# Seven more products without use on TensorE, ahead of the keys of image block 2

## The diff under test

Two further `busy` products stand before `attend(1, 1)`, the fourth attention product, and five further ones between it and the keys of block 2. The three `busy` near the end of the list only get other numbers. The rest of the diff is the same list broken into lines elsewhere.

```diff
-            run(turn, 1, 0, 2); busy(21); busy(22); attend(1, 0); busy(23); busy(24); busy(25); attend(1, 1); busy(26)
-            busy(27); run(keys, 2, 0, 2); values(2); run(back, 2, 0, 8); run(scores, 2, 0, 2); values(3)
+            run(turn, 1, 0, 2); busy(21); busy(22); attend(1, 0); busy(23); busy(24); busy(25); busy(26); busy(27)
+            attend(1, 1); busy(28); busy(29); busy(30); busy(31); busy(32); busy(33); busy(34); run(keys, 2, 0, 2)
+            values(2); run(back, 2, 0, 8); run(scores, 2, 0, 2); values(3); run(scores, 3, 0, 2)
...
-            busy(28); busy(29); busy(30); run(mlp, 7)
+            run(out_product, 6); run(mlp, 5); run(out_product, 7, 0, 3); run(mlp, 6); out_product(7, 3); busy(35)
+            busy(36); busy(37); run(mlp, 7)
```

More of the change, by code:

```diff
@@ L516, in _ @@
             busy(15); attend(0, 0); busy(16); busy(17); values(1); attend(0, 1); busy(18); busy(19); busy(20)
-            run(turn, 1, 0, 2); busy(21); busy(22); attend(1, 0); busy(23); busy(24); busy(25); attend(1, 1); busy(26)
-            busy(27); run(keys, 2, 0, 2); values(2); run(back, 2, 0, 8); run(scores, 2, 0, 2); values(3)
-            run(scores, 3, 0, 2); run(out_product, 0, 0, 2); run(turn, 2, 0, 2); out_product(0, 2); attend(2, 1)
-            out_product(0, 3); run(out_product, 1, 0, 2); attend(2, 0); run(turn, 3, 0, 2); out_product(1, 2)
@@ L521, in _ @@
[L521 to L530, removed]
@@ L531, in _ @@
-            busy(28); busy(29); busy(30); run(mlp, 7)
+            run(turn, 1, 0, 2); busy(21); busy(22); attend(1, 0); busy(23); busy(24); busy(25); busy(26); busy(27)
+            attend(1, 1); busy(28); busy(29); busy(30); busy(31); busy(32); busy(33); busy(34); run(keys, 2, 0, 2)
+            values(2); run(back, 2, 0, 8); run(scores, 2, 0, 2); values(3); run(scores, 3, 0, 2)
+            run(out_product, 0, 0, 2); run(turn, 2, 0, 2); out_product(0, 2); attend(2, 1); out_product(0, 3)
+            run(out_product, 1, 0, 2); attend(2, 0); run(turn, 3, 0, 2); out_product(1, 2); mlp(0, 0); attend(3, 1)
@@ new lines, in _ @@
+            mlp(0, 1); attend(3, 0); mlp(0, 2); out_product(1, 3); mlp(0, 3); run(keys, 3, 0, 2); back(3, 0)
+            run(mlp, 1, 0, 2); run(back, 3, 1, 3); mlp(1, 2); run(back, 3, 3, 8); run(scores, 4, 0, 2); mlp(1, 3)
+            values(4); run(out_product, 2, 0, 3); scores(5, 0); turn(4, 0); out_product(2, 3); turn(4, 1)
+            scores(5, 1); out_product(3, 0); attend(4, 1); values(5); run(out_product, 3, 1, 4); attend(4, 0)
+            turn(5, 0); mlp(2, 0); attend(5, 0); turn(5, 1); run(mlp, 2, 1, 3); attend(5, 1); mlp(2, 3)
@@ new lines, in _ @@
+            run(keys, 4, 0, 2); run(back, 4, 0, 3); run(mlp, 3, 0, 3); run(back, 4, 3, 8); run(scores, 6, 0, 2)
+            values(6); run(scores, 7, 0, 2); run(turn, 6, 0, 2); values(7); out_product(4, 0); attend(6, 1)
+            out_product(4, 1); attend(6, 0); turn(7, 0); mlp(3, 3); turn(7, 1); attend(7, 0)
+            run(out_product, 4, 2, 4); out_product(5, 0); attend(7, 1); run(out_product, 5, 1, 4); run(mlp, 4)
+            run(out_product, 6); run(mlp, 5); run(out_product, 7, 0, 3); run(mlp, 6); out_product(7, 3); busy(35)
```

## The computation

```python
out = batchnorm(x, bn1_g, bn1_b, bn1_m, bn1_v)         # x: (128, 512, 14, 14)
qkv = dsconv(out, w_qkv_dw, w_qkv_pw)                  # 3x3 per channel, then 512 -> 1536
q, k, v = jnp.split(qkv, 3, axis=1)
k = bilinear_to_7(k)
v = bilinear_to_7(v)
attn = jnp.einsum('bhid,bhjd->bhij', q, k)             # 4 heads, 196 queries, 49 keys
attn = jax.nn.softmax((attn + bias) * SCALE, axis=-1)
o = jnp.einsum('bhij,bhjd->bhid', attn, v)
out = dsconv(o, w_out_dw, w_out_pw) + x
residue = out
out = jax.nn.relu(batchnorm(out, bn2_g, bn2_b, bn2_m, bn2_v))
out = jnp.einsum('bchw,oc->bohw', out, w_mlp)
return out + residue
```

## Where the time went without the edit

| | us |
|---|---|
| time, median of 3 runs | 337.61 (337.56 to 337.72) |
| the profiled execution's own time | 338.36 |
| its span, slowest core (core 3) | 336.6 |
| PE / DVE / POOL / ACT busy in it | 316.0 / 273.4 / 228.4 / 193.8 |
| the 62 records of `busy` (31 products, two records each), one record | 0.492 (median) |

### Its profile

One profiled execution on the slowest core, in us unless ns is written; L12 is line 12 of the kernel. 1 busy time (PEld: TensorE's weight loads), 2 busy tenths in 40 slices (PEclk: granted clock), 3 DMA queues, 4 the chain that ended last, 5 costly groups with the idle time before them and its releaser, 6 DMA issues.

```text
span 336.6 us, 4947 instructions; the slowest of 8 cores (332.5 to 336.6 us)
## 1 busy us (share of the span) xinstructions
PE 316.0 (94%) x1730; PEld 277.1 (82%) x1730; DVE 273.4 (81%) x354; ACT 193.8 (58%) x345; POOL 228.4 (68%) x218
## 2 busy tenths in 40 slices
PE   5999989976999998979999999999999999999996
PEld 2559977534989897868899988989988999999976
DVE  4999979999699998999999999899951399980212
ACT  4477375651675379567664676766244766756230
POOL 6488717898316748999435979856479286988450
PEclk9999999998799999999999999999999999999999
DMA  7996100330103500041830200000330112423322
GB/s 175 226 308 202 53 20 1 79 54 27 48 0 74 142 3 1 0 121 48 215 120 0 74 24 2 2 0 24 104 113 26 48 43 59 132 58 95 97 72 95
DMA packets 17464, 25.14 MB, mean 75 GB/s; under 512 B 5694, under 2 KB 14112, under 8 KB 17184
## 3 DMA queue, kind: packets, MB, share of 16 engines
q1 hardware_dynamic: 17440, 24.82, 26.8%
HBM read 18.40 MB, written 6.42 MB: 74 GB/s over the span
## 4 chain that ended last, share of the span: by engine, by line
PE 58%; DVE 18%; POOL 11%; ACT 5%; issue 5%; DMA 1%; POOLq 0%; SPq 0%; ACTq 0%; DVEq 0%
PE mm_ps L486 21%; DVE conv_ps L840 15%; PE att_ps L450 9%; PE mm_ps L402 7%; PE mm_ps L433 7%; PE mm_ps L417 4%; PE mm_ps L386 4%; PE mm_ps L363 3%; DVE y_stage L840 2%; POOL y_stage L938 2%; PE att_ps L474 2%; POOL h_lo L979 1%; POOL res L974 1%; POOL o_lo L955 1%; DMA res<-x 1%
## 5 line engine op out<-in xcount | busy, mean ns | idle before, releaser
L840 DVE SCALAR_TENSOR_TENSOR conv_ps<-o_pad,par,conv_ps 128x784 f32<-128x784 f32 (+1 forms) x140 | 110.1, 869 | 14.7 <-ACT conv_ps L647 14.2
L840 DVE SCALAR_TENSOR_TENSOR conv_ps<-x_pad,par,conv_ps 128x784 f32<-128x784 f32 x84 | 80.5, 1026 | 1.5 <-ACT conv_ps L639 1.5
L486 PE MATMUL mm_ps<-h_hi,wm_hi 128*128 128x392 f32 x128 | 45.4, 354 | 2.2 <-ACT z_sb L747 1.2
L486 PE MATMUL mm_ps<-o_hi,wo_hi 128*128 128x392 f32 x128 | 44.9, 351 | 0.6 <-POOL o_lo L955 0.3
L450 PE MATMUL att_ps<-a_sb,y_sb 128*98 128x196 f32 x256 | 44.4, 330 | 0.9 <-ACT a_sb L692 0.9
L974 POOL TENSOR_TENSOR res<-z_sb,res 128x392 f32<-128x392 f32 x32 | 32.7, 1026 | 17.3 <-ACT z_sb L728 12.9
L486 PE MATMUL mm_ps<-h_hi,wm_lo 128*128 128x392 f32 x128 | 43.7, 341 | 0.0
L486 PE MATMUL mm_ps<-o_lo,wo_hi 128*128 128x392 f32 x128 | 43.6, 341 | 0.0
L486 PE MATMUL mm_ps<-o_hi,wo_lo 128*128 128x392 f32 x128 | 43.6, 340 | 0.0
L486 PE MATMUL mm_ps<-h_lo,wm_hi 128*128 128x392 f32 x128 | 43.6, 340 | 0.0
L450 PEld LDWEIGHTS att_ps<-a_sb,y_sb 128*98 128x98 f32 x256 | 41.8, 165 | 2.1 <-ACT a_sb L692 1.6
(11 more groups left out here) (83 smaller groups left out, 628.1 us busy)
## 6 DMA issues: line engine op xcount, KB each, us to landing
res<-x SPq DMA_DIRECT2D x32, 196.0 KB, 3.6
out<-res SPq DMA_DIRECT2D x32, 196.0 KB, 2.1
x_in<-x SPq DMA_DIRECT2D x12, 392.0 KB, 5.2
x_in<-x SPq DMA_DIRECT2D x8, 196.0 KB, 4.9
wk<-w_k SPq DMA_DIRECT2D x1, 1024.0 KB, 8.5
res<-w_v SPq DMA_DIRECT2D x4, 256.0 KB, 7.1
res<-w_out SPq DMA_DIRECT2D x4, 256.0 KB, 5.7
wq<-w_q SPq DMA_DIRECT2D x1, 1024.0 KB, 8.7
```

Of the source, the lines that this page charges most:

```text
L486: last = nc.tensor.matmul(to[:, 0:PAIR], w[name][:, at:at + P], r(s), start=(s == 0 and m == 0), stop=(s == T - 1 and m == 2))
L840: nc.vector.scalar_tensor_tensor(out=dst, in0=inner(pad, images, dy, dx, r0, rows), scalar=taps[:, 9 * t + step:9 * t + step + 1], in1=acc ...
```

## Timing with the edit

New time over old: 0.9937, so faster.

| | before | after |
|---|---|---|
| time, median | 337.67 us (337.56 to 337.84, 4 runs) | 335.71 us (335.39 to 336.21, 4 runs) |
| the profiled execution's own time | 338.36 us | 335.39 us |
| its slowest core | 336.6 us | 333.6 us |

The ratio is 0.9937, 95% interval 0.9922 to 0.9952: 2.0 us faster by the medians. The two profiled executions are 2.97 us apart. The lines of the kernel's own steps behind the change carry numbers one higher than before.

What follows compares the result with a forecast made beforehand. GpSimd sets the start of the last keys, TensorE their end, and VectorE waits behind them. 3.4 - 0.2, capped by VectorE's 3.06, gave about 3.0 us gained; forecast 334.4 us, range 333.5 to 336.3.

Steps and rivals of the forecast that it cites:

- The rests cost the clock, and filling them keeps it: TensorE on core 3 runs at 0.50 after idling 2.01 and 2.95 us; with no long idle stretch, clock stays 1.00.
- The added work lies in time that was idle: Seven products add 4.9 us: two fill 1.4 of the 2.01 us rest, five take 3.5; keys 0.2 us late at worst.
- The keys are on the path, capped by VectorE's wait of 3.06 us: ScalarE takes block 2's keys before writing the next first tap, for which VectorE idled 3.06 us; this caps the gain.
- Little is given back later: VectorE paces the stretch after the keys, so little of the gain was expected to be given back; no size given.
- The sum: 3.4 - 0.2, capped at about 3.0 us, taken off the median: Keys 3.4 us shorter, less 0.2 us late start, capped by VectorE's 3.06 us idle: about 3.0 us gained.
- The 3.4: 26 records of keys on TensorE, 7.57 us at half clock, would take 26 x 0.16 = 4.2 us: 3.4 us less.
- The cap of 3.06: VectorE's idle time on core 3 until the next first tap came, 3.06 us, as upper limit of the gain.
- The term of 3.0: Expected total gain of about 3.0 us: 3.4 - 0.2, capped by VectorE's idle 3.06 us.
- the forecast slowest core of 333.4: Cores 0, 2, 3 and 6 had spans of 335.9 to 336.6 us; the slowest should fall to about 333.4.
- The rival: Clock falls anyway, five products take 7.0 us, keys start 3.5 us late and run slowly: about 341 us; slower 0.06.

## Looking back

### Why the prediction was right, and where its sum was off

The main cause of the gain: before the change TensorE rested for 2.95 us until the fourth channel tile for the keys of block 2 was there, and on four of eight cores (0, 2, 3 and 6) its granted clock was 0.50 in 82 to 86 us. 26 records of the keys took 7.57 us there. With five products in that rest and two in the one before, every core had a clock of 1.00 in the keys, their 26 weight loads took 4.28 us in place of 7.27, VectorE's idle time of 3.06 us behind them was gone, and the slowest core's span fell from 336.6 to 333.6 us. The median time went from 337.67 to 335.71 us.

The runs that separate the causes were made on two other chips. There some or all of the cores were granted only 0.81 of the clock for long stretches; on the second of these chips cores 0 to 3 were not (mean clock 0.988 to 1.000), and they are called undisturbed here.

Point by point:

- *The rests cost the clock, and filling them keeps it.* Right. With only the two products ahead of the fourth attention product, the clock still fell in the keys on three of four undisturbed cores (0.57 to 0.59 in 82 to 86 us) and on 13 of the 16 cores traced on both chips; with only the five in the rest of 2.95 us it fell in the keys on none of 16. The rest does not bring the fall each time: before the change core 7 kept 1.00 behind the same 2.95 us. The Trainium skill, "TensorE: Matmul & The Clock Gate", section "What's actually happening", has the rule: "the default state is throttled, and activity releases the throttle." By that rule the products of no use buy the higher level with activity alone; the trace agrees, 0.50 before and 1.00 after in the same 4 us.
- *The added work lies in time that was idle.* Right. The prediction had the products at 0.70 us each and the keys at worst 0.2 us late. The seven that now stand between the attention product and the keys took 4.85 us, 0.69 each, and the fourth tile's weights began loading 0.05 us after the tile was there.
- *The keys are on the path, capped by VectorE's wait of 3.06 us.* Right. With five more products put between the two halves of the keys, so that the second half came 3.3 us late at full clock, VectorE waited 3.38 us and the four undisturbed cores took 3.2 us more in the mean than with the five products alone (2.8 and 3.0 on the two that had no fall of the clock anywhere).
- *Little is given back later.* Right. Before the change, VectorE's step behind the keys began 3.09 us later on core 3, where the clock fell, than on core 7, where it did not, and its last softmax step still 3.05 us later. The two profiled executions, 338.36 and 335.39 us, are 2.97 us apart.
- *The sum: 3.4 - 0.2, capped at about 3.0 us, taken off the median.* Mis-sized; by the medians the gain is 1.96 us (337.67 to 335.71), and the time lay inside the forecast range because that was wide (333.5 to 336.3 us).
  - The 3.4 set the length of the 26 records at half clock (7.57 us) against 26 steps from one record to the next (4.2 us). Like with like, it is 7.57 against the 4.58 us that core 7 took for the same records, 3.0 us, or 7.27 against 4.28 us by the weight loads. The cap of 3.06 hid this.
  - The term of 3.0 was read on core 3 of one execution, whose own time of 338.36 was 0.75 us above the median of 337.61 from which it was subtracted. In that execution time and slowest span are 1.76 us apart, and in the four after it 1.7 to 1.8; so the median of 337.61 answers, by estimate, to a slowest core of some 335.85, not 336.6.
  - The steps do not give the forecast of 334.4 us either: 337.61 - 3.0 is 334.6, and the forecast slowest core of 333.4 with those 1.76 us is 335.2, much nearer to what was measured.
  - The slowest core after was not at 333.4 but at 333.6, 333.8, 334.2 and 334.5 us in the four executions. The one of 333.6, in the profiled execution, had a fall to 0.62 at 126 to 130 us. What made single cores reach 333.8 to 334.5 in the other three, at a mean clock of 0.999 or 1.000, stays open: those have no trace. 335.85 less the middle of the four, 334.0, is 1.85, near the 1.96 measured.

The rival, that the clock falls all the same and the added products only make the keys late, did not happen in the full change. Half of it did with the five alone: on one undisturbed core a fall behind the rest of 2.10 us stretched the products ahead of the keys by 6.22 - 4.85 = 1.4 us, and the core took 334.3 us where its neighbour without the fall took 332.9. It happened on 6 of the 16 cores traced, and on none of the 24 that also had the two products ahead of the attention product. That is what the two are for.

### What to carry to other kernels

Where an engine that paces a stretch waits behind TensorE, look at TensorE's granted clock just behind each rest, core by core: here four cores were 3 us slower than the other four at the same list of work, and the clock was the difference. A product of no use is free only if it ends before the data that the next real product needs; count its length at the lower clock too, and fill the rest ahead of it as well, or the fall moves under the fillers. Compare the length of a group at the lower clock with the same group on a core that kept the higher one, not with a number of steps. Price such a gain on the median execution and on the slowest of all cores, not on the one core and execution that the profile shows.

### What the runs showed of the hardware

- *Equal rests, unequal clocks.* With only the two products ahead of the fourth attention product, core 0 kept 1.00 behind rests of 0.81 and 2.96 us, while core 3 fell to 0.59 behind 0.76 and 2.95. Before the change cores 1, 4 and 5 fell at 75 to 78 us (0.64, 0.74 and 0.67), cores 0, 2, 3 and 6 at 82 to 86 us (0.50), core 7, with rests of 2.04 and 2.95 us like these four, not at all. The Trainium skill, "TensorE: Matmul & The Clock Gate", section "What's actually happening", says that the stretches over which activity is judged run freely and don't restart with the kernel, so that the place of a change of clock differs from run to run; the spread over cores fits that, though no run here shows those stretches themselves.
- *A third level, 0.81.* On the two chips of the experiments long stretches were at 0.81, by the traces and the mean clocks: on one (351.63 us for the kernel before) on four cores in most executions and on two in three of them, on the other (363.30 us) on all eight. There the gain is not to be had in the same way: with the five products ahead of the keys alone the medians of the program were 1.55 and 0.8 us above those of the kernel before; the full change was not run there. The Trainium skill, "TensorE: Matmul & The Clock Gate", section "Seeing it yourself", tells of a limit on peak current that takes a whole die to 13/16 once three of its cores run dense matmuls.
